# In slots with two contents and a values group, the values group is issued behind both contents

**Profiler page.** The page is one execution under the profiler, slowest core; times in us unless marked ns, Lnnn a source line. Parts: engine busy times, 40 slices in busy tenths (PEclk is TensorE's granted clock), DMA queues, the critical chain, the costliest instruction groups (busy, mean ns, idle before and its releaser), DMA issues.

```text
span 1416.5 us, 29401 instructions
## 1 busy us (share of the span) xinstructions
PE 1208.2 (85%) x11804; PEld 603.1 (43%) x11804; DVE 981.7 (69%) x2112; ACT 868.0 (61%) x1115; POOL 381.2 (27%) x569
## 2 busy tenths in 40 slices
PE   3688888899888999889989899899989899888874
PEld 2333344445444444444444444444444435344323
DVE  5688677667776677668676777667777687666633
ACT  1035666667666666576667676676666676575652
POOL 4143721222131310322213220323203210133551
PEclk9579999999999999899999999999999999999978
DMA  8201432323341232303423231403423041211110
GB/s 258 82 28 42 155 128 70 119 67 101 88 140 38 79 100 60 118 21 125 118 76 106 63 117 41 140 18 121 122 68 103 26 152 29 67 48 48 39 54 16
DMA packets 108872, 120.14 MB, mean 85 GB/s; under 512 B 12096, under 2 KB 95168, under 8 KB 108736
## 3 DMA queue, kind: packets, MB, share of 16 engines
q1 hardware_dynamic: 100288, 90.38, 20.7%
q0 software_dynamic: 8448, 27.88, 6.6%
HBM read 78.63 MB, written 40.89 MB: 84 GB/s over the span
## 4 chain that ended last, share of the span: by engine, by line
PE 55%; DVE 25%; ACT 8%; issue 5%; DMA 4%; POOL 1%; SPq 1%; POOLq 0%; DVEq 0%; ACTq 0%
DVE mx L1273 17%; PE PS L1034 15%; PE PS L997 11%; PE PS L1016 6%; PE PS L953 4%; ACT PR L822 4%; PE PS L936 3%; PE PS L956 3%; PE PS L940 2%; PE PS L977 2%; PE PS L1003 2%; DVE st L1163 2%; PE PS L1022 1%; PE PS L916 1%; DMA x<-orec 1%
## 5 line engine op out<-in xcount | busy, mean ns | idle before, releaser
L1273 DVE TENSOR_REDUCE mx<-PS 128x1 f32<-128x512 f32 (+3 forms) x1280 | 754.6, 632 | 263.7 <-PE PS L1003 170.4
L822 ACT ACTIVATE PR<-PS 128x1024 f32<-128x1024 f32 (+3 forms) x768 | 596.4, 808 | 320.2 <-PE PS L1022 212.5
L997 PE MATMUL PS<-Kop,Qop 64*128 64x512 bf16 (+3 forms) x1536 | 390.3, 340 | 113.0 <-DVE mx L1273 106.0
L1034 PE MATMUL PS<-PR,vbuf 128*32 128x512 f32 (+3 forms) x3072 | 340.4, 513 | 1.3 <-ACT PR L822 1.3
L1016 PE MATMUL PS<-Qop,Kop 64*128 64x512 bf16 (+3 forms) x1536 | 314.1, 334 | 15.0 <-ACT PR L822 10.0
L997 PEld LDWEIGHTS PS<-Kop,Qop 64*128 64x128 bf16 x1536 | 107.8, 94 | 351.8 <-DVE mx L1273 271.6
L1016 PEld LDWEIGHTS PS<-Qop,Kop 64*128 64x128 bf16 x1536 | 97.5, 94 | 160.7 <-issue 74.6
L1003 PE MATMUL PS<-idb,mk 64*128 64x64 bf16 (+1 forms) x1536 | 165.9, 203 | 0.0
L1022 PE MATMUL PS<-idb,mk 64*128 64x64 bf16 x2048 | 149.3, 193 | 0.0
L1003 PEld LDWEIGHTS PS<-idb,mk 64*128 64x128 bf16 x1536 | 128.1, 97 | 46.7 <-issue 6.1
L621 POOL CAST mp<-negm 128x16 bf16<-128x16 f32 x64 | 15.9, 249 | 489.1 <-DVE negm L1280 489.1
(11 more groups left out here) (103 smaller groups left out, 1110.1 us busy)
## 6 DMA issues: line engine op xcount, KB each, us to landing
Qop<-qst SPq DMA_DIRECT2D x64, 256.0 KB, 2.7
Kop<-kst SPq DMA_DIRECT2D x64, 256.0 KB, 3.1
kst<-parts SPq DMA_DIRECT2D x32, 256.0 KB, 2.7
qst<-parts SPq DMA_DIRECT2D x16, 384.0 KB, 2.6
kst<-parts SPq DMA_DIRECT2D x32, 128.0 KB, 2.4
qst<-parts SPq DMA_DIRECT2D x16, 256.0 KB, 2.7
Qop<-mrow SPq DMA_DIRECT2D x256, 3.0 KB
onum<-osb SPq DMA_DIRECT2D x256, 16.0 KB
```

Source lines behind the costliest of these rows:

```text
L822: act.activation(PR[:, c % 4, :, 0:n], PS[:, 2 * (c % 2):2 * (c % 2) + 2, 0:n], ACT.Exp)\
L997: last = pe.matmul(PS[:, bank, n * e:n * e + n], Qop[r, par, a, P * i:P * i + P], Kop[r, kb, a, 512 * c:512 * c + n], start=e == 0, stop=n ...
L1034: last = pe.matmul(PS[32 * h:32 * h + 32, 4, q0 - 512 * qh:512], vbuf[:, par, kt, h, :], PR[:, 2 * (t % 2) + h // 2, h % 2, 0:n], start=t ...
L1273: dve.tensor_reduce(mx[:, par, i, 2 * heads[0] + j:2 * heads[-1] + j + 1:2, c], PS[:, bank, 0:n * len(heads)].rearrange("p (h n) -> p h n" ...
```

**Starting point.**

| what | number |
|---|---|
| time, median of 3 runs | 1408.53 us (1408.29 to 1410.82) |
| the profiled execution: its own time | 1418.29 us |
| its span in the trace | 1416.5 us |
| TensorE matmul busy | 1208.2 us, 85% |
| VectorE busy | 981.7 us, 69% |
| ScalarE busy | 868.0 us, 61% |
| TensorE share of the chain that ended last | 55% |
| VectorE share of that chain | 25% |
| TensorE busy from 413 to 582 us, a stretch of 169 us | 153.07 us |

**Reference program.**

```python
# x: 2 sequences x 1024 tokens x 128; xn = layernorm(x)
out = x + transformer(xn) + mixture(xn)
# transformer: 4 layers, 16 heads of 8 columns, causal ALiBi attention
for i in range(4):
    n = layer_norm(x, ln1_w[i], ln1_b[i])
    q, k, v = split(n @ Wi[i].T + bi[i])
    attn = softmax(q @ k.T / sqrt(8) + mask)       # mask: causal, plus a slope per head
    x = x + (attn @ v) @ Wo[i].T + bo[i]
    n = layer_norm(x, ln2_w[i], ln2_b[i])
    x = x + gelu(n @ W1[i].T + b1[i]) @ W2[i].T + b2[i]
# mixture: 8 experts, the best 2 of each token, weighted by a softmax of two
```

**Change tried.** The core of the diff (the body of `content` moves into the loop unchanged):

```diff
-                        jobs = [(U, par, s // 2 - 1)] if s % 2 == 1 and s >= 3 else []
+                        for n, (spots, kind, which) in enumerate(contents):
+                            if SLOTS * j + s in spots:
+                                if seventh[0]:
+                                    pe.wait_ge(S["s_p1m"], seventh[0])
+                                    seventh[0] = 0
...
                         if s == 0 and not (f is None and j == 0):
-                            jobs = [(U - 1, 1 - par, JOBN - 1)]
-                        due = [n for n, (spots, _, _) in enumerate(contents) if now in spots]
-                        for n in due[:1]:
-                            content(n, now, U, par)
-                        for job in jobs:
-                            p2_values(*job)
-                        for n in due[1:]:
-                            content(n, now, U, par)
+                            p2_values(U - 1, 1 - par, JOBN - 1)
+                        if s % 2 == 1 and s >= 3:
+                            p2_values(U, par, s // 2 - 1)
```

More of the change, by code:

```diff
@@ L1052, in first_pass_step @@
                         seventh[0] = P1N * (U + 1) + k + 1
[L1054 to L1079, removed]
                 for j in range(PH):
@@ L1083, in phase @@
                     for s in range(SLOTS):
-                        now = SLOTS * j + s
                         for k in steps_at(b, f, q, j, 2 * s):
-                            first_pass_step(U, par, j, nth, k, base + sum(e[0][0] < now for e in contents))
+                            first_pass_step(U, par, j, nth, k, base + sum(e[0][0] < SLOTS * j + s for e in contents))
                             latest = P1_STEPS[k][1]
@@ L1089, in phase @@
                         for k in steps_at(b, f, q, j, 2 * s + 1):
-                            first_pass_step(U, par, j, nth, k, base + sum(e[0][0] < now for e in contents))
+                            first_pass_step(U, par, j, nth, k, base + sum(e[0][0] < SLOTS * j + s for e in contents))
                             latest = P1_STEPS[k][1]
-                        jobs = [(U, par, s // 2 - 1)] if s % 2 == 1 and s >= 3 else []
-                        if s == 0 and not (f is None and j == 0):
-                            jobs = [(U - 1, 1 - par, JOBN - 1)]
@@ L1095, in phase @@
-                        due = [n for n, (spots, _, _) in enumerate(contents) if now in spots]
-                        for n in due[:1]:
-                            content(n, now, U, par)
-                        for job in jobs:
-                            p2_values(*job)
-                        for n in due[1:]:
-                            content(n, now, U, par)
+                        for n, (spots, kind, which) in enumerate(contents):
[3 more added lines that the diff above has]
+                                    seventh[0] = 0
+                                if kind[:4] == "turn" and which == 1:
+                                    turn(base + n, U, par, 1)
+                                if kind[:4] == "turn" and which == 0:
+                                    turn(base + n, U + 1, 1 - par, 0)
+                                if kind == "xt":
+                                    group_turn(base + n, group_of(which, b, f))
+                                if kind == "h":
+                                    h_piece(base + n, which[0], f, group_of(which[0], b, f), which[1], row)
+                                if kind == "wo":
+                                    attention_out(base + n, 2 * p - 2 + which, f, row, which)
+                                if kind == "ln2":
+                                    norm_turn(base + n, 4 * p + 4 + which, row, which)
+                                if kind == "ln1":
+                                    norm_turn(base + n, 4 * p + 6 + which, row, which)
+                                if kind in ("q", "k", "v"):
+                                    project(base + n, "qkv".index(kind), q, row, which)
+                                if kind == "y":
+                                    for t in range(4):
+                                        if spots[t] == SLOTS * j + s:
+                                            y_piece(base + n, which, g0 + done.index(which), group_of(which, b, f), t)
```

**Forecast.** The prediction took in-order TensorE as the bound, busy 153.07 of 169 us in the stretch examined. About 20 us lost over 25 slots, half given back, left 10 us net: 1418 us, between 1411 and 1427 us.

**Outcome.** New time over old: 1.0149, so slower.

| | before | after |
|---|---|---|
| time, median | 1409.67 us (4 runs, 1408.29 to 1417.28) | 1433.41 us (4 runs, 1432.66 to 1436.94) |
| ratio after to before | | 1.0149, 95% interval 1.0121 to 1.0177 |
| the profiled execution: time, span | 1418.29, 1416.5 us | 1432.66, 1430.9 us |

The kernel is slower by 1.49% (1.21% to 1.77%), 21 us of 1409.67; the two medians themselves lie 23.7 us apart. The forecast was 1418 us, with a range of 1411 to 1427 us. The profiled execution of before lies 8.6 us over the median of its kernel, that of after 0.8 us under its own. So the two profiled executions are only 14.4 us apart.

The account below looks back on a forecast made before the run.

Parts of the forecast that it names:

- The h piece cannot start earlier; TensorE stands idle through the emptying, and the 1.07 us of values come after it.: Slot 23, even phase: ScalarE empties bank 7 until 446.38 us, so TensorE idles until then and 1.07 us of values follow.
- 0.8 us a slot, 25 slots lose about 20 us.: In the 25 changed slots, uncovered emptying (0.6 to 0.7 us) plus hand-over costs TensorE about 20 us, before anything is given back.
- the h piece of slot 22: Slot 22: this piece waits 0.61 us for ScalarE; a TensorE that comes later waits less there.
- I take half as given back: 10 us net.: Whole kernel: shorter waits on ScalarE and VectorE return half of the about 20 us lost, leaving 10 us.
- The 106.0 us that TensorE idles on VectorE's row maxima: Whole kernel, 3.3 us a unit: VectorE catches up there while TensorE stands, so part of the delay is given back.
- The forecast's other side, 1407 us by earlier second contents: Existing waits swallow all the delay; second contents run earlier where VectorE or ScalarE is quick, bringing later stages forward: 1407 us.

**Why the prediction was wrong in size.**

The direction and the main mechanism were right: all pieces of matrix work outside attention (the contents) share bank 7, TensorE runs its instructions in order, and the values group (the exponentials times V) was what it did between two contents while the bank of the first was emptied. The main cause of the slowdown is that this wait is no longer covered: TensorE's idle time in front of the four kinds of content concerned rose by 15.4 us. Two runs show that it is the missing cover. With the order of before kept, but TensorE made to wait for the bank in front of the values group, the kernel took 1.0147 times its time before (1.0113 to 1.0181), against 1.0149 (1.0121 to 1.0177) with the change itself. With the values in front of both contents, early but again covering nothing, it took 1.0203 (1.0171 to 1.0235), so late values are not the cause.

Point by point:

- *"The h piece cannot start earlier; TensorE stands idle through the emptying, and the 1.07 us of values come after it."* Right. In slot 23 of an even phase, where two pieces of the feed-forward product h follow each other, the second waits 1.28 us in place of 0.28, and the values group, which was off the chain of waits that sets the end, is on it with 1.00 us. With the change in this slot alone, the stretch around it (between two of ScalarE's evictions of the attention sums, slot 9 to slot 0 of the next unit) grew by 1.00 us, from 30.45 to 31.45, in each of the three even phases.
- *"0.8 us a slot, 25 slots lose about 20 us."* The waits measured less, net of what shrank. The four changed slots of an even phase cost 0.85 (two of them) + 1.00 + 0.53 = 2.4 us, 0.6 us a slot. In slot 15 what the values had covered is not the bank but a gelu: y waits 0.94 us for it in place of 0.38. Where a later piece had waited on ScalarE, as the h piece of slot 22 had for 0.61 us, that wait did shrink, as was said; this is in the 0.6.
- *"I take half as given back: 10 us net."* This is the step that failed: half was too much. About 14 us stayed in place of 10: TensorE's waits grew by 13.6 us over the trace, and by the estimate further down 13 to 15 us of the loss do not hang on the clock. Behind the changed slots of an even phase nothing comes back: in the first one the next four such stretches took 24.77, 9.99, 19.11 and 11.84 us before and 24.80, 10.00, 19.11 and 11.84 us after. The 106.0 us that TensorE idles on VectorE's row maxima fell only to 102.1. The forecast read them as VectorE being behind, so that a pause of TensorE would let it catch up. But VectorE waits for TensorE as well, and its waits grew with TensorE's pauses. Those in front of the maxima, before and then after (waiting engine and line, what it waited for: us in total, times, longest):

```profile
DVE mx L1273 <- PE PS L1003: 170.4, 213, 3.7
DVE mx L1273 <- PE PS L997: 85.3, 110, 3.2
```

```profile
DVE mx L1264 <- PE PS L1003: 193.6, 209, 6.1
DVE mx L1264 <- PE PS L997: 81.7, 104, 3.2
```

  The two together rose by 23.2 - 3.6 = 19.6 us. The kernel's first pass hands a bank from one engine to the other and back; that a late TensorE therefore moves the loop as a whole is how these rows are read here, and no run tests it by itself.
- *A term that the sum lacked: the granted clock.* In the unit that follows slot 23 of an even phase the clock falls to 0.50 for three to four us, in all three even phases after and in none before; it makes that stretch about 1.5 us longer, some 4.5 us over the three. With all changed slots but slot 23 the clock stayed at 1.00 there and the stretch took 19.26 us in place of 20.8. With slot 23 alone it fell in one phase of three. Over whole executions the term is smaller, as the clock fell less elsewhere: it took 77 us in the mean of the four of the changed kernel, and 75 and 76 us in the means of before in the two later sessions, so about 2 us more. The Trainium skill, in "TensorE: Matmul & The Clock Gate", section "A second HAM failure mode: psum-queue depth-cycling", tells of another kernel where short idles between groups of matmuls made the clock swing between its two levels, at a cost in throughput. The trace here agrees in so far as a drop to 0.50 follows some 8 us behind an uncovered wait of 1.28 us; that this wait alone brought the drop in only one phase of three shows that it is not the whole cause.

The estimate: the span of an execution times its mean granted clock is about the span without the time that the lower clock took. It is 1354.5 to 1355.4 us in the four executions after, 1340.0 us in the profiled one before, and 1341.5 and 1339.7 us in the means of before in the two later sessions. The difference, 13 to 15 us, agrees with TensorE's waits in the two traces, which rose by 13.6 us, from 187.3 to 200.9 us. With the values in front of both contents it is 14 us as well (1355.9 to 1341.5), and the clock took 14 us more, which is why that kernel came out slower still.

What stays open: the 13 to 15 us and the 2 us of the clock are 15 to 17 us; the measured 1.49% is 21 us, with an interval of 17 to 25. Three of the four times of before that the 1.49% rests on lie at 1408 to 1411 us, while in the two later sessions the medians of before were 1417.66 and 1418.31 us. The granted clocks of those four executions are not on record, so whether the rest is the clock was not separated. Why the clock falls where it does stays open too. The forecast's other side, 1407 us by earlier second contents, did not come about: in slot 23 the second h piece starts right behind the eviction, 0.05 us after its end before and 0.06 us after it now, so the second content there did not start earlier against what releases it.

**What to carry to other kernels.**

Between two pieces of work that share one PSUM bank, put independent work of about the length of the wait between them. What it saved here was close to the smaller of the two lengths: 1.00 us where a values group of 1.07 us had covered a wait of 1.28 us, 0.53 us where one of 0.64 us had covered one of 0.87 us. Idle time that an engine spends on another is slack only if the other is busy then: look whether that one idles on the first, and if both wait on each other, do not count on a delay coming back; here 106.0 us of such idling gave back 3.9 us at most. When an edit opens new gaps on TensorE, look at the granted clock of the stretch behind them as well.

**What was not expected of the hardware.**

The granted clock fell to 0.50 about 8 us behind waits of about 1 us each, though TensorE was busy for 27.44 of the 32.31 us of the stretch with these waits. The stretch with the drop had a mean clock of 0.92 in three of three phases with all changed slots and 1.00 in three of three without slot 23; with slot 23 alone it was 1.00 in two and 0.91 in one. Where the clock fell, it added about 1.5 us to waits that had cost 1.9 us. And one execution of before shows how much the same work differs with the clock: the stretch of slots 13 and 21 took 32.64, 34.93 and 31.24 us in the three odd phases, at clocks of 0.95, 0.85 and 1.00.
